# Earlier issue point for the first key chunks, and another order of the diagonal score blocks, in a fused attention and FFN kernel

## Chip, cores and metric

The kernel runs on all 8 cores of one Trainium2 chip. Each core works on two of the 16 sequences and exchanges nothing with the others. The metric is the device time of the slowest core in microseconds (us).

## What is computed

For x of shape (16, 4096, 1024) in float32, with weights of width 1024 and an FFN of width 4096:

```python
xn = layernorm(x)
Q = xn @ Wq + bq;  K = xn @ Wk + bk;  V = xn @ Wv + bv
S_ = tril(einsum('bqd,bkd->bqk', Q, K)) / sqrt(1024)
A = softmax(S_, axis=2)                       # masked places hold 0, not -inf
attn = einsum('bqk,bql->bql', A, V)           # k is summed over A alone: row sum of A times V[q]
h = gelu(einsum('bsd,fd->bsf', xn, ternary(W1)) + b1)
ffn = einsum('bsf,df->bsd', h, ternary(W2)) + b2
return x + attn + ffn
```

The second einsum of the attention keeps the query index on both sides, so V at the query's own place is scaled by the sum of its softmax row. The kernel still computes all scores, takes their exponentials and adds these up.

## The kernel before

**Tiling.** A super block (`sup`) has 256 rows, a pair `u` has two of them, 512 rows. A sequence has 8 pairs (`gp` is 0 to 7), a core has 16 pairs. The main order per core is: the attention of pair 0, the preparation of the ternary weights, and then for each u from 1 the FFN of the two blocks of pair u-1, with loads of x between them, followed by the attention of pair u. The last two FFN calls close the program.

**How order is kept.** An emitter writes one list of instructions for each engine and for the SP and POOL queues; each list runs strictly in the order of emission. It remembers who last wrote and who last read each named buffer, and puts a semaphore wait on an instruction where one is needed. All instructions are issued by one helper, so the profile puts them all at line 704; groups are told apart by their tiles.

**Attention of a pair** (`emit_attn_pair`). First 16 transposes per block (`ps_qk` from `xnbf`), then the Q and K projections, 128 matmuls of 256 columns each, alternating between the two banks of `ps_qk`; ScalarE adds the bias and writes `qt` and `ktcur`. POOL writes `ktcur` to `kthbm` in HBM for later pairs. Older keys are read back in chunks of 512 keys: chunk c goes into half c % 2 of `ktbuf`, with two DMAs on the SP queue that share a semaphore and so run one behind the other. Chunks 0 and 1 are issued ahead of the loop over chunks, chunk c+2 behind the matmuls of chunk c. There are gp such chunks.

Scores of the four groups of 128 queries (`qp` 0 to 3) have a PSUM bank each: qp 0 and 1 the two banks of `ps_s`, qp 2 and 3 the two banks of `ps_qk`. For each chunk each group takes 8 matmuls of 512 columns; behind each group ScalarE takes the exponentials with a row sum (`term`: an ACTIVATE into `dump` and an accumulator read), and only then is the bank free.

Behind the chunks come the keys of the pair itself. The **strips** are the full blocks left of the diagonal: qp 1 has one of 128 columns, qp 2 one of 256, qp 3 one of 256 and one of 128, in the same bank. The **diagonal** blocks are 128x128, one for each qp: 8 matmuls, then VectorE multiplies with the triangle mask into the single buffer `msk`, then ScalarE takes the exponentials of `msk`. The next mask product can't overwrite `msk` before that. Last, 16 small VectorE instructions form the row factors `rr` (`emit_rfinal`).

**FFN of a block** (`emit_ffn`). `emit_h(0)` writes bank 0 of `ps_qk` and `emit_h(1)` bank 1, with 8 matmuls of 256 columns each (`xnt`, `w1t_sb`); ScalarE applies GELU into `hT`. `emit_v(0)` writes both banks of `ps_s` (two matmuls with the bias row `bvb2` and 16 with `wv_sb`). Then 32 steps of `emit_o2` add into the banks of `ps_o2a` and `ps_o2b`, interleaved with further `emit_h`, while chunks of the second weight matrix are streamed into `w2buf` through the SP queue.

Of the kernel before, what the change touches and what calls it, by code (L numbers as in the profile page):

```python
# [16 lines left out]
NJ = 8  # L17
# [84 lines left out]
def build_program(nc, B, SEQ):  # L102
    NST = SEQ // 256
# [18 lines left out]
    kthbm = nc.dram_tensor("kthbm", [B * NST * 8 * 128, 256], BF16, kind="Internal")  # L122
# [6 lines left out]
    def sb(name, shape, dt):  # L129
        return ctx.enter_context(nc.sbuf_tensor(name, shape, dt))  # L130
# [9 lines left out]
    ktbuf = sb("ktbuf", [128, 2 * 4096], BF16)  # L140
# [39 lines left out]
    s_kt = [em.sem("s_kt0"), em.sem("s_kt1")]  # L180
# [10 lines left out]
    DMA = em.dma  # L191
# [25 lines left out]
    for w_hh, w_ss, key in ((wq_h, wq_sb, "wq"), (wk_h, wk_sb, "wk"), (wv_h, wv_sb, "wv")):  # L217
# [3 lines left out]
            writes=[key])  # L221
# [167 lines left out]
    def emit_ln_finish(sup):  # L389
        p = sup % 2  # L390
        for i in range(2):
            buf = xld[:, p * 2048 + i * 1024:p * 2048 + (i + 1) * 1024]
            bkey = f"xld{p}{i}"
            mean, meank = slot(f"mean{i}_{p}")
            rstd, rstdk = slot(f"rstd{i}_{p}")
            E("vector", "tensor_scalar",
              (xnbf[:, i * 1024:(i + 1) * 1024], buf, mean, rstd, ALU.subtract, ALU.mult),
              reads=[bkey, meank, rstdk], writes=[f"xnbf:{i}"])
            E("vector", "tensor_copy",
              (xbfres[:, p * 2048 + i * 1024:p * 2048 + (i + 1) * 1024], buf),  # L400
              reads=[bkey], writes=[f"xbfres:{p}:{i}"])
# [23 lines left out]
    def emit_attn_pair(u):  # L425
        NPB = NST // 2
        b, gp = divmod(u, NPB)
        pp = u % 2
        cbase = pp * 48

        for half in range(2):
            sup = 2 * u + half
            if half == 1:
                emit_ln_finish(sup)
            p = sup % 2
            xntv = xnt[:, p * 2048:(p + 1) * 2048]
            for i in range(2):
                grp = []
                for j in range(NJ):
                    grp.append(("transpose",  # L440
                                (psqk_bf[:, i * 1024 + j * 128:i * 1024 + (j + 1) * 128],
                                 xnbf[:, i * 1024 + j * 128:i * 1024 + (j + 1) * 128],
                                 ident[:]), {}))
                E("tensor", None, None, group=grp,
                  reads=[f"xnbf:{i}", "ident"], writes=[f"psqk:{i}"])
                E("vector", "tensor_copy",
                  (xntv.rearrange("p (j c) -> p j c", j=NJ)[:, :, i * 128:(i + 1) * 128],
                   psqk_bf[:, i * 1024:(i + 1) * 1024].rearrange("p (j c) -> p j c", j=NJ)),
                  reads=[f"psqk:{i}"], writes=[f"xnt:{p}"])

        for wsb, wkey, bias_sb, bias_key, dest, destkey in (
                (wq_sb, "wq", bql, "bql", qt, "qt"),
                (wk_sb, "wk", bkl, "bkl", ktcur, "ktcur")):
            for mj in range(NJ):
                bank = mj % 2
                grp = []
                for half in range(2):
# [9 lines left out]
                  reads=[wkey, "xnt:0", "xnt:1"], writes=[f"psqk:{bank}"])  # L467
# [4 lines left out]
                  reads=[f"psqk:{bank}", bias_key], writes=[destkey])  # L472

        for half in range(2):
# [4 lines left out]
                reads=["ktcur"], writes=[f"kthbm:{b}:{2 * gp + half}"])  # L479

        nch = gp

        def load_ktchunk(c):
            cb = c % 2
            for gg in range(2):
                kb = (b * NST + 2 * c + gg) * 8 * 128
                DMA("sync", s_kt[cb],
                    ktbuf[:, cb * 4096:(cb + 1) * 4096].rearrange(
                        "p (j gg c) -> p gg j c", j=NJ, gg=2)[:, gg],
                    kthbm.ap()[kb:kb + 1024, :].rearrange("(j p) c -> p j c", p=128),  # L490
                    reads=[f"kthbm:{b}:{2 * c + gg}"],
                    writes=[f"ktbuf:{cb}"])

        for c in range(min(nch, 2)):
            load_ktchunk(c)

        state = [{"n": 0} for _ in range(4)]

        def term(qp, src_ap, src_keys, width):
            st = state[qp]  # L500
            idx = st["n"]
            st["n"] += 1
            cs = css[:, cbase + qp * 12 + idx:cbase + qp * 12 + idx + 1]
            csk = f"css:{pp}:{qp}:{idx}"
            dpar = em_dump_next()
            E("scalar", "activation",
              (dump[:, dpar * 1024:dpar * 1024 + width], src_ap, AF.Exp),
              {"scale": 1.0 / 32.0, "accum_out": cs},
              reads=src_keys, writes=[f"dump:{dpar}", csk])
# [4 lines left out]
        for c in range(nch):  # L514
            cb = c % 2
            for qp in range(4):
# [3 lines left out]
                for j in range(NJ):  # L520
# [5 lines left out]
                  reads=["qt", f"ktbuf:{cb}"], writes=[bkey_ps])  # L526
                term(qp, ps, [bkey_ps], 512)
            if c + 2 < nch:
                load_ktchunk(c + 2)
        for qp in range(1, 4):  # L530
            rem = qp * 128
            start = 0
            while rem > 0:
                w = min(256, rem)
                pst, off, bkey_ps = SB4[qp]
                ps = pst[:, off:off + w]
                grp = []
                for j in range(NJ):
                    grp.append(("matmul",
                                (ps, qt[:, j * 512 + qp * 128:j * 512 + (qp + 1) * 128],  # L540
                                 ktcur[:, j * 512 + start:j * 512 + start + w]),
                                {"start": j == 0, "stop": j == NJ - 1}))
                E("tensor", None, None, group=grp, reads=["qt", "ktcur"], writes=[bkey_ps])
                term(qp, ps, [bkey_ps], w)
                start += w
                rem -= w
        for qp in range(4):
            pst, off, bkey_ps = SB4[qp]
            ps = pst[:, off:off + 128]
            grp = []  # L550
            for j in range(NJ):
                grp.append(("matmul",
                            (ps, qt[:, j * 512 + qp * 128:j * 512 + (qp + 1) * 128],
                             ktcur[:, j * 512 + qp * 128:j * 512 + (qp + 1) * 128]),
                            {"start": j == 0, "stop": j == NJ - 1}))
            E("tensor", None, None, group=grp, reads=["qt", "ktcur"], writes=[bkey_ps])
            mv = msk[:, 0:128]
            E("vector", "tensor_tensor", (mv, ps, trilm[:], ALU.mult),
              reads=[bkey_ps, "trilm"], writes=["msk"])
            term(qp, mv, ["msk"], 128)  # L560
# [111 lines left out]
    emit_ln_stats(1)  # L672
    emit_ln_finish(0)
    emit_attn_pair(0)
    if NSUP > 2:
        emit_x_loads(2)
    emit_prep()
    for u in range(1, NP):
        emit_ffn(2 * u - 2)
        if 2 * u + 1 < NSUP:  # L680
            emit_x_loads(2 * u + 1)
        emit_ln_finish(2 * u)
        emit_ffn(2 * u - 1)
        if 2 * u + 2 < NSUP:
            emit_x_loads(2 * u + 2)
        emit_attn_pair(u)
# [67 lines left out]
```

How the kernel before makes its waits and increments, by code:

```python
        def go(eng):  # L698
            for waits, group, (s, amt) in lst:
                for ws, wv in waits:
                    eng.wait_ge(ws.h, wv)
                last = None
                for method, args, kwargs in group:
                    last = getattr(eng, method)(*args, **kwargs)
                if last is not None and s is not None:
                    last.then_inc(s.h, amt)
```

## Time and profile before

| | |
|---|---|
| median of 3 runs | 3740.52 us (3739.89 to 3742.42) |
| profiled execution, time | 3740.14 us |
| profiled execution, span of the slowest core (core 4) | 3738.6 us |
| spans of the 8 cores | 3694.5 to 3738.6 us |
| TensorE matmul busy, core 4 | 3151.8 us (84%) |
| ScalarE busy | 1153.8 us (31%) |
| VectorE busy | 559.7 us (15%) |

A view of waits lists who was idle and what ended the idle time. A timeline lists instructions in order of time, with neighbours of one kind merged into a row: start, duration, engine, line, operation, output and inputs, count, and in brackets the idle time ahead of it and its releaser. The end of a matmul in it lies some 0.17 us behind the start of the next one on the same engine, because matmuls are pipelined; where a group's length on the engine matters, start is subtracted from start.

### The profile page before, as it was taken

How to read it: one execution, taken by the hardware profiler on the slowest of the kernel's cores; microseconds unless marked ns; L12 is line 12 of the kernel's file. 1: busy time of each engine (PE TensorE's matmuls, PEld its weight loads, DVE VectorE, ACT ScalarE, POOL GpSimd, SP SyncE). 2: the span in 40 equal slices, each digit the busy share in tenths (PEclk: the TensorE clock that was granted, in tenths of full speed). 3: DMA queues.
4: the chain of work that ended last, by engine and by line, in shares of the span. 5: the costliest groups of instructions: out<-in, count | busy, mean ns of one | idle time of the engine just before them, and what ended most of it. 6: DMA issues, size and time to landing. Idle time of an engine off the chain costs nothing.

```text
span 3738.6 us, 57447 instructions; the slowest of 8 cores (3694.5 to 3738.6 us)
## 1 busy us (share of the span) xinstructions
PE 3151.8 (84%) x21214; PEld 2054.3 (55%) x21512; DVE 559.7 (15%) x1036; ACT 1153.8 (31%) x2414; POOL 91.4 (2%) x119
## 2 busy tenths in 40 slices
PE   2221598989898989989889898989898989989998
PEld 2121356665566565655646656666566565656655
DVE  1143311111110110102001111111110110101000
ACT  1443223232323323232322323232323323332332
POOL 0001000000000000000000000000000000000000
PEclk9655699999999999999999999999999999999999
DMA  6667542434343333433334242424343333434334
GB/s 125 214 226 244 162 150 96 153 96 147 102 142 123 130 124 95 159 108 129 116 101 158 93 147 94 153 91 153 101 141 124 130 125 99 162 100 136 111 111 140
DMA packets 298513, 496.67 MB, mean 133 GB/s; under 512 B 14596, under 2 KB 129284, under 8 KB 294150
## 3 DMA queue, kind: packets, MB, share of 16 engines
q1 hardware_dynamic: 278998, 427.97, 35.3%
q0 software_dynamic: 19248, 65.02, 5.8%
q8 instruction: 183, 3.00, 0.3%
q14 instruction: 84, 0.69, 0.1%
HBM read 440.50 MB, written 58.72 MB: 134 GB/s over the span
## 4 chain that ended last, share of the span: by engine, by line
PE 71%; DMA 18%; DVE 4%; issue 3%; ACT 3%; SPq 0%; DVEq 0%; ACTq 0%; POOL 0%; POOLq 0%
PE ps_qk L704 38%; PE ps_s L704 11%; PE ps_o2a L704 11%; PE ps_o2b L704 10%; DMA w2buf<-w2t 7%; DMA ktbuf<-kthbm 4%; DMA outst<-w 2%; ACT dump L704 1%; DMA xld<-x 1%; ACT ktbuf L704 1%; DMA xld<-w 1%; DMA w2t<-ktbuf 1%; DVE ktbuf L704 1%; DVE xnbf L704 1%; DVE xnt L704 1%
## 5 line engine op out<-in xcount | busy, mean ns | idle before, releaser
L704 PE MATMUL ps_qk<-xnt,w1t_sb 128*128 128x256 bf16 x8192 | 1060.7, 273 | 22.0 <-DVE msk L704 18.1
L704 PEld LDWEIGHTS ps_qk<-xnt,w1t_sb 128*128 128x128 bf16 x8192 | 800.5, 98 | 327.9 <-issue 26.2
L704 ACT ACTIVATE hT<-ps_qk,b1l 128x256 bf16<-128x256 f32 x1024 | 481.3, 473 | 1528.1 <-PE ps_qk L704 1527.7
L704 PE MATMUL ps_o2a<-w2buf,hT 128*128 128x512 bf16 x1952 | 589.2, 379 | 53.8 <-DMA w2buf<-w2t 47.4
L704 PE MATMUL ps_o2b<-w2buf,hT 128*128 128x512 bf16 x1952 | 589.6, 380 | 5.0
L704 PEld LDWEIGHTS ps_o2b<-w2buf,hT 128*128 128x128 bf16 x2048 | 200.0, 98 | 242.7 <-issue 1.1
L704 PE MATMUL ps_qk<-xnt,wq_sb 128*128 128x256 bf16 x2048 | 260.8, 296 | 18.3 <-DVE xnt L704 18.3
L704 PEld LDWEIGHTS ps_o2a<-w2buf,hT 128*128 128x128 bf16 x2048 | 188.7, 98 | 115.7 <-issue 94.2
L704 PEld LDWEIGHTS ps_qk<-xnt,wq_sb 128*128 128x128 bf16 x2048 | 216.2, 106 | 62.7 <-issue 22.1
L704 DVE TENSOR_SCALAR sts<-sts 128x1 f32<-128x1 f32 x192 | 29.0, 152 | 1463.0 <-ACT dump L704 1454.5
L704 PE MATMUL ps_s<-ktbuf,qt 128*128 128x512 bf16 x872 | 206.5, 389 | 42.7 <-DMA ktbuf<-kthbm 41.3
L704 PE MATMUL ps_s<-wv_sb,xnt 128*128 128x512 bf16 x960 | 228.8, 380 | 10.3 <-issue 10.0
L704 PE MATMUL ps_qk<-xnt,wk_sb 128*128 128x256 bf16 x2048 | 226.2, 273 | 0.0
L704 PEld LDWEIGHTS ps_qk<-xnt,wk_sb 128*128 128x128 bf16 x2048 | 200.4, 98 | 23.2
L704 PE MATMUL ps_qk<-ktbuf,qt 128*128 128x512 bf16 x878 | 201.6, 379 | 0.9
L704 PE MATMUL ps_qk<-ident_sb,xnbf 128*128 128x128 bf16 x512 | 50.2, 266 | 153.7 <-DVE xnbf L704 153.6
L704 ACT ACTIVATE qt<-ps_qk,bql 128x512 bf16<-128x512 f32 x128 | 87.9, 687 | 289.1 <-PE ps_qk L704 289.1
L704 PEld LDWEIGHTS ps_s<-ktbuf,qt 128*128 128x128 bf16 x896 | 87.9, 100 | 154.7 <-issue 61.6
L704 PE MATMUL ps_qk<-ident_sb,ktbuf 128*128 128x128 bf16 x512 | 59.7, 309 | 127.3 <-DVE ktbuf L704 90.3
L704 DVE TENSOR_TENSOR msk<-ps_s,trilm_sb 128x128 f32<-128x128 f32 x32 | 9.3, 291 | 1008.7 <-PE ps_s L704 998.3
L704 PEld LDWEIGHTS ps_s<-wv_sb,xnt 128*128 128x128 bf16 x1024 | 89.8, 98 | 120.0 <-issue 29.5
L704 PEld LDWEIGHTS ps_qk<-ktbuf,qt 128*128 128x128 bf16 x896 | 87.6, 98 | 105.7
(66 smaller groups left out, 1638.0 us busy)
## 6 DMA issues: line engine op xcount, KB each, us to landing
w2buf<-w2t SPq DMA_DIRECT2D x512, 512.0 KB, 3.8
ktbuf<-kthbm SPq DMA_DIRECT2D x112, 512.0 KB, 4.5
xld<-x SPq DMA_DIRECT2D x64, 512.0 KB, 5.2
outst<-w SPq DMA_DIRECT2D x32, 1024.0 KB, 5.4
xld<-w SPq DMA_DIRECT2D x32, 1024.0 KB, 5.7
out<-outst POOLq DMA_DIRECT2D x64, 512.0 KB, 3.3
kthbm<-ktcur POOLq DMA_DIRECT2D x32, 512.0 KB, 3.8
w2t<-ktbuf POOLq DMA_DIRECT2D x16, 512.0 KB, 5.3
```

What stands on the lines that cost most here:

```text
L704: last = getattr(eng, method)(*args, **kwargs)
```

## The change

The first two key chunks are issued at the head of `emit_attn_pair` instead of just ahead of the loop over chunks. The strips are emitted in the order qp 2, 3, 1 instead of 1, 2, 3, and the diagonal blocks in the order 2, 3, 0, 1 instead of 0, 1, 2, 3. Banks, sizes and counts of all instructions stay.

```diff
@@ emit_attn_pair
         cbase = pp * 48
 
+        nch_pre = gp
+        for c in range(min(nch_pre, 2)):
+            cb = c % 2
+            for gg in range(2):
+                kb = (b * NST + 2 * c + gg) * 8 * 128
+                DMA("sync", s_kt[cb],
+                    ktbuf[:, cb * 4096:(cb + 1) * 4096].rearrange(
+                        "p (j gg c) -> p gg j c", j=NJ, gg=2)[:, gg],
+                    kthbm.ap()[kb:kb + 1024, :].rearrange("(j p) c -> p j c", p=128),
+                    reads=[f"kthbm:{b}:{2 * c + gg}"],
+                    writes=[f"ktbuf:{cb}"])
+
         for half in range(2):
@@
-        for c in range(min(nch, 2)):
-            load_ktchunk(c)
-
         state = [{"n": 0} for _ in range(4)]
@@
-        for qp in range(1, 4):
+        for qp in (2, 3, 1):
             rem = qp * 128
@@
-        for qp in range(4):
+        for qp in (2, 3, 0, 1):
             pst, off, bkey_ps = SB4[qp]
             ps = pst[:, off:off + 128]
```

## Rows read from the trace of the kernel before

**Rows 1.** The page: span of the cores, and busy time by engine.

```profile
span 3738.6 us, 57447 instructions; the slowest of 8 cores (3694.5 to 3738.6 us)
...
PE 3151.8 (84%) x21214; PEld 2054.3 (55%) x21512; DVE 559.7 (15%) x1036; ACT 1153.8 (31%) x2414; POOL 91.4 (2%) x119
```

**Rows 2.** View of waits, core 4: total us, times, longest us.

```profile
PE ps_o2a L704 <- DMA w2buf<-w2t: 47.4, 55, 2.9
PE ps_s L704 <- DMA ktbuf<-kthbm: 41.3, 20, 3.6
...
PE ps_qk L704 <- DVE msk L704: 18.1, 15, 1.3
...
PE ps_qk L704 <- ACT dump L704: 14.4, 16, 1.0
```

**Rows 3.** Timeline of the SP queue, pair 15, from 3492 to 3520 us.

```profile
3491.55 11.60 SPq L704 DMA_DIRECT2D ktbuf<-kthbm  x4
```

**Rows 4.** Timeline, head of the attention of pair 15.

```profile
3506.92 16.24 PE L704 MATMUL ps_qk<-xnt,wq_sb 128*128 128x256 bf16 x128 [1.12 <-DVE xnt L704]
...
3523.00 14.14 PE L704 MATMUL ps_qk<-xnt,wk_sb 128*128 128x256 bf16 x128
...
3537.19 3.40 PE L704 MATMUL ps_s<-ktbuf,qt 128*128 128x512 bf16 x15
...
3553.32 3.61 PE L704 MATMUL ps_s<-ktbuf,qt 128*128 128x512 bf16 x16 [2.37 <-DMA ktbuf<-kthbm]
```

**Rows 5.** Timeline, strips of pair 15 and the first diagonal blocks.

```profile
3590.99 0.61 PE L704 MATMUL ps_s<-ktcur,qt 128*128 128x128 bf16 x8
3591.30 0.60 ACT L704 ACTIVATE dump<-ps_qk 128x512 bf16<-128x512 f32 x1 [1.04 <-PE ps_qk L704]
...
3591.79 0.19 ACT L704 ACTIVATION_READ_ACCUMULATOR dump<-ps_qk 128x1 f32 x1
...
3593.49 0.38 ACT L704 ACTIVATE dump<-ps_qk 128x256 bf16<-128x256 f32 x1 [0.40 <-PE ps_qk L704]
3593.77 0.19 ACT L704 ACTIVATION_READ_ACCUMULATOR dump<-ps_qk 128x1 f32 x1
...
3594.22 0.61 PE L704 MATMUL ps_qk<-ktcur,qt 128*128 128x128 bf16 x8 [0.88 <-ACT dump L704]
...
3594.66 1.06 PE L704 MATMUL ps_s<-ktcur,qt 128*128 128x128 bf16 x16
```

**Rows 6.** Timeline, mask products of pair 15 and start of the FFN.

```profile
3595.38 0.29 DVE L704 TENSOR_TENSOR msk<-ps_s,trilm_sb 128x128 f32<-128x128 f32 x1 [88.71 <-PE ps_s L704]
...
3596.32 0.29 DVE L704 TENSOR_TENSOR msk<-ps_s,trilm_sb 128x128 f32<-128x128 f32 x1 [0.65 <-ACT dump L704]
...
3597.81 1.98 PE L704 MATMUL ps_qk<-xnt,w1t_sb 128*128 128x256 bf16 x16 [1.20 <-DVE msk L704]
...
3598.21 0.29 DVE L704 TENSOR_TENSOR msk<-ps_qk,trilm_sb 128x128 f32<-128x128 f32 x1 [0.65 <-ACT dump L704]
...
3599.72 0.38 PE L704 MATMUL ps_s<-bvb,ones_sb 1*128 1x512 bf16 x1
...
3600.36 0.84 ACT L704 ACTIVATE hT<-ps_qk,b1l 128x256 bf16<-128x256 f32 x2
...
3601.82 0.16 DVE L704 TENSOR_TENSOR rr<-sts 128x1 f32<-128x1 f32 x1
...
3604.02 0.60 PE L704 MATMUL ps_o2a<-bvb,ones_sb 1*128 1x512 bf16 x2
```

**Rows 7.** Timeline of PE, pair 8 (gp = 0, no chunks).

```profile
2101.64 0.61 PE L704 MATMUL ps_s<-ktcur,qt 128*128 128x128 bf16 x8 [0.98 <-ACT ktcur L704]
...
2108.45 1.98 PE L704 MATMUL ps_qk<-xnt,w1t_sb 128*128 128x256 bf16 x16 [1.20 <-DVE msk L704]
2110.37 0.39 PE L704 MATMUL ps_s<-bvb,ones_sb 1*128 1x512 bf16 x1
```

**Rows 8.** Timeline, first instruction of the preparation behind pair 0.

```profile
112.14 1.89 ACT L704 ACTIVATE ktbuf<-outst 128x2048 bf16<-128x2048 f32 x1
```

## Prediction

> **What bounds the kernel now.** I read the page's busy times first: the matmuls take 3151.8 of 3738.6 us, no other engine is above a third [rows 1]. So time moves only where TensorE's idle time or its count of matmuls moves, and the change touches no count. Next the view of waits, TensorE's lines [rows 2]. Four of them bear on the change: 41.3 us in 20 waits for key chunks, 18.1 us in 15 waits of `emit_h(0)` for a mask product (1.2 us at each of the 15 attention phases that an FFN follows), 14.4 us in 16 waits for an exponential (0.9 us each, the second strip block of qp 3), and 47.4 us in 55 waits for `w2buf`, which nothing here edits. Then the timelines of pair 15, the SP queue's [rows 3] and the engines' [rows 4 to 6], to see what stands ahead of each wait; then pair 8 and pair 0, which have no chunks [rows 7, 8].
>
> **Part one, the earlier issue point.** Only an instruction that passes others on its own queue moves. Between the new place and the old one the function emits TensorE, VectorE and ScalarE work and two DMAs on POOL, but nothing on SP. The waits that a load needs (the writer of its `kthbm` rows, the last reader of its half of `ktbuf`, its own semaphore) all belong to earlier pairs, so they are the same at both places. SP's list and TensorE's waits on it should come out unchanged. The trace agrees that there is nothing to win: the first four loads of pair 15 are dispatched from 3491.55 to 3503.15 [rows 3]. The second load of each chunk waits until the first has landed, so 11.6 us with two such waits in it means some 5 us for a load, and the last lands near 3508. Their first reader starts at 3537.19 with no wait [rows 4]. The wait of 2.37 us comes at 3553.32, the third chunk, whose loads can't be issued before chunk 0 is used up. That wait stays. Cost and gain: 0. What covers the first loads is the two projections, 30 us [rows 4]; without that cover a pair with chunks would pay the 10 us of two loads in a row, but the edit leaves it.
>
> On the DMA side the Trainium skill says, in DMA: Bandwidth & Descriptors, section Rules for kernel authors, to issue a DMA early and wait for its semaphore late. Taken for this edit it would promise part of the 41.3 us, giving some 3699 us at the best; by the rows, the loads that are moved are early already and the sum gets nothing.
>
> **Part two, the new order of strips and diagonal blocks.** I write the schedule of pair 15 anew with durations of its own rows. Lengths on TensorE, start to start: 8 matmuls of 128 columns 0.44 (3590.99 to 3591.43), 8 of 256 columns 0.87 (14.14 us for 128 is 0.109 each) [rows 4, 5]. From the end of a group to its exponential 0.31 (the last chunk group ends at 3590.99, its ACTIVATE starts at 3591.30). From the end of an accumulator read to the matmul that it frees 0.26 (3593.96 to 3594.22) [rows 5]. From the end of a diagonal group to its mask product 0.28 (the first ends at 3595.10). The mask products follow each other at 0.94, as each waits for the exponential of the one before in the single `msk`; 0.26 lies between a mask product's end and the matmul that it frees [rows 6].
>
> Before: strips from 3590.99, a stall of 1.05 in start-to-start terms ahead of 3594.22 (0.88 in the waits), four diagonal groups to 3596.43. `emit_h(0)` needs bank 0 of `ps_qk`, so the third mask product, and starts at 3597.81, a stall of 1.38. `emit_h(1)` waits some 0.1 for the fourth. `emit_v(0)` starts at 3599.72 [rows 6].
>
> After: qp 2 takes bank 0 from 3590.99 to 3591.86. The first block of qp 3 needs bank 1, whose 512-wide exponential ends at 3591.98; with 0.26 it starts at 3592.24. This is a new wait of 0.38, since qp 1's block no longer stands between. It ends at 3593.11; its exponential needs 0.32 + 0.28 + 0.19 + 0.26 = 1.05, as before, so the second block starts at 3594.16 and ends at 3594.60. Then qp 1 to 3595.04, diagonal 2 to 3595.48. The mask products start at 3595.76, which is 0.38 later than before, and the other diagonal groups end by about 3596.9 (diagonal 3 may wait under 0.1 for its bank, behind which nothing on the path hangs). `emit_h(0)` needs only the first mask product (done 3596.05) and `emit_h(1)` the second (3596.99), so both run without a wait, 3596.87 to 3598.61. What is late next is `emit_v(0)`: its one group writes both banks of `ps_s`, so it waits for the fourth mask product, 3595.76 + 3 x 0.94 + 0.29 + 0.26 = 3599.13. So the 1.2 us wait is not saved whole: of 1.38 + 0.1, a new 0.38 at the strips and 0.5 ahead of `emit_v(0)` are given back. Gain 3599.72 - 3599.13 = 0.59 us for a pair with chunks.
>
> Behind that point all is hidden: ScalarE's table load and GELU, at 3600.36 to 3601.20 now, come 0.38 later, and their reader starts at 3604.02 - 0.59 = 3603.4, so 1.8 us remain; the row factors, ready at 3601.98 now, come at 3602.4, while their first user waits for the end of `emit_v(0)`, after 3603 [rows 6]. The w2 loads follow the key loads on SP and are issued as before.
>
> Pair 8 has no chunk ahead of its strips, so there is no 0.38. In it the first strip starts at 2101.64 and `emit_v(0)` at 2110.37, 8.73 later; the chain of masks begins 2.43 ahead of 2108.45, at 4.38 from the start, in both orders alike, and `emit_v(0)` then stands at 4.38 + 3.37 = 7.75: gain about 0.95 [rows 7]. Pair 0 is followed by the preparation, whose first ScalarE instruction stands at 112.14 right behind the last exponential of the masks [rows 8]; that chain ends at the same time in both orders: gain 0.
>
> **Sum.** 14 pairs x 0.59 = 8.3, pair 8 gives 0.95, pair 0 nothing: 9.2 us. The profiled execution has 3738.6 of span and 3740.14 of time; minus 9.2 is 3730.9. The median of the runs shown is 0.4 above that execution, so 3731.3 us. Bounds of what no row shows directly: each new wake-up (three instead of two that cost) may need another 0.05 to 0.1, which makes 0.45 a pair with chunks and 7 us in all; if the mask chain does not hold `emit_v(0)` back, the gain is that of `emit_h(1)`, 3598.76 - 3597.74 = 1.02 a pair and 15.5 us in all. I take 0.59, since each piece of it is a gap seen within the same 14 us.
>
> **Rivals.** Within 0.2% (7.5 us; about what a measurement of this kernel can tell from no change): the gain is real but smaller, or the DMA waits swallow it. For it: the cores' spans of 3694.5 to 3738.6 [rows 1] show that cores with the same work differ by 44 us, and the 47.4 us of w2 waits [rows 2] can shift by a few microseconds; against it, the three runs differ by only 2.5 us. It gives 3733 to 3739, typically 3736.
>
> The earlier loads pay after all: if all 41.3 us of key waits fell away beside the sum above, 3690 us; if only a third, 3717. Against it stands that the moved loads never had a waiter.
>
> Slower: the clock. The head of pair 15 shows the price of a fall: the Q projection takes 16.24 us for the 128 matmuls that take 14.14 for K, 2.1 us more, behind a long idle stretch [rows 4]. If the new sequence of short waits (0.38, 1.05, 0.5) brought such a fall, 15 joins would cost 31 us against 9 gained: 3762 us. It eats the gain from one fall in three or four joins on (9.2 of 31), and makes the kernel slower by over the bound from one in two. Against it: the present stalls of 1.05 and 1.38 leave the matmuls behind them at full pace (16 of 256 columns in 1.98 us [rows 6]) and the new ones are shorter. The Trainium skill, TensorE: Matmul & The Clock Gate, section A second HAM failure mode: psum-queue depth-cycling, says that small idle gaps between groups that cycle through banks can make the clock swing; by it the 3762 would hold, by the rows at this join nothing happens.
>
> **Chances.** 74% my mechanism with 0.45 to 1.02 a pair (3724.5 to 3733.5), a small part of which ends just under the bound; 20% the small or swallowed gain; 2% the key waits; 4% slower (clock, or a worse phase against the other cores' transfers). That makes faster 0.72, same 0.24, slower 0.04. The range 3723 to 3738 takes in both ends of my mechanism and most of the second case.
>
> **What would show it.** Right: SP's issue times relative to the phase as before; waits for key chunks again near 41 in some 20; "ps_qk waits for msk" gone from TensorE's waits and in its place `ps_s` waiting for msk, 15 times some 0.35 (0.52 less the 0.17 by which a matmul's end overlaps the next start); "ps_qk waits for ACT dump" grown from 14.4 by 14 x 0.2 (0.38 less 0.17) for the new strip wait; `emit_v(0)` at 8.1 instead of 8.73 from the first strip matmul. Wrong: first strip of qp 3 waiting over 0.8, a granted clock under 1.00 at the join, or key waits well under 41.

## The result and the profile after

Over 42 runs of each kernel the changed one has a median of 3733.07 us and the one before 3742.29 us, 9.2 us apart. In some executions of either kernel the cores of one die or both show a lower granted clock and take longer (here 16 of the 42 before and 9 of the 42 after, all above 3800 us), so the other runs alone, with medians of 3739.6 and 3730.1 us, give the ratio here and the ratios and mean-core differences below. It is 0.9979, with a 95% interval of 0.9970 to 0.9989: a gain of some 4 to 11 us, outside the scatter but at the edge of the 0.2% that was named as the bound.

The page after: span, and busy time by engine. The span of the slowest core went from 3738.6 to 3731.5 us [rows 1].

```profile
span 3731.5 us, 57779 instructions; the slowest of 8 cores (3681.2 to 3731.5 us)
...
PE 3178.7 (85%) x21512; PEld 2055.8 (55%) x21512; DVE 562.7 (15%) x1036; ACT 1155.1 (31%) x2414; POOL 89.2 (2%) x119
```

The larger matmul count than in [rows 1] is no extra work: some matmul records are missing from the trace of before, while the weight loads are 21512 in both.

The view of waits after, TensorE's lines on core 1 (total us, times, longest us):

```profile
PE ps_s L713 <- DVE sts L713: 134.4, 17, 66.8
...
PE ps_o2a L713 <- DMA w2buf<-w2t: 49.3, 59, 2.9
PE ps_s L713 <- DMA ktbuf<-kthbm: 38.4, 18, 3.7
...
PE ps_qk L713 <- ACT dump L713: 14.1, 16, 1.0
PE ps_qk L713 <- PE ps_qk L713: 3.1, 14, 0.3
```

The line "ps_qk waits for msk" of [rows 2] is gone. Two new ones stand in its place: 14 waits of 0.22 us put down to `ps_qk` itself (the first block of qp 3, in the 14 pairs with chunks), and 15 more waits of `ps_s` on VectorE, put down to a small instruction (`sts`) that follows the fourth mask product, where the prediction had expected the name `msk`. The key waits are where they were.

The SP queue after, around pair 15, and TensorE's first reader of these loads:

```profile
3482.32 10.86 SPq L713 DMA_DIRECT2D ktbuf<-kthbm  x4
```

```profile
3528.66 3.62 PE L713 MATMUL ps_s<-ktbuf,qt 128*128 128x512 bf16 x16
```

The timeline of pair 15 after, from the first strip matmul to the GELU of the FFN:

```profile
3584.32 1.04 PE L713 MATMUL ps_qk<-ktcur,qt 128*128 128x256 bf16 x8
3584.64 0.60 ACT L713 ACTIVATE dump<-ps_qk 128x512 bf16<-128x512 f32 x1 [1.04 <-PE ps_qk L713]
3585.13 0.19 ACT L713 ACTIVATION_READ_ACCUMULATOR dump<-ps_qk 128x1 f32 x1
...
3585.57 1.03 PE L713 MATMUL ps_qk<-ktcur,qt 128*128 128x256 bf16 x8 [0.22 <-PE ps_qk L713]
...
3587.48 0.61 PE L713 MATMUL ps_qk<-ktcur,qt 128*128 128x128 bf16 x8 [0.88 <-ACT dump L713]
...
3589.09 0.29 DVE L713 TENSOR_TENSOR msk<-ps_qk,trilm_sb 128x128 f32<-128x128 f32 x1 [91.61 <-PE ps_qk L713]
...
3590.20 1.91 PE L713 MATMUL ps_qk<-xnt,w1t_sb 128*128 128x256 bf16 x16
...
3591.92 0.29 DVE L713 TENSOR_TENSOR msk<-ps_s,trilm_sb 128x128 f32<-128x128 f32 x1 [0.65 <-ACT dump L713]
...
3592.50 0.37 PE L713 MATMUL ps_s<-bvb,ones_sb 1*128 1x512 bf16 x1 [0.39 <-DVE sts L713]
...
3594.08 0.84 ACT L713 ACTIVATE hT<-ps_qk,b1l 128x256 bf16<-128x256 f32 x2
...
3596.79 0.60 PE L713 MATMUL ps_o2a<-bvb,ones_sb 1*128 1x512 bf16 x2
```

From the first strip matmul, the second block group now starts at 1.25, the mask products at 4.77, `emit_h(0)` at 5.88 and `emit_v(0)` at 8.18. Before, these last three were at 4.39, 6.82 and 8.73 [rows 5, 6]. GELU still ends 1.9 us ahead of the group that reads it.

**A finer ruler.** The time of the slowest core scatters by some microseconds through transfers. So I cut TensorE's timeline of each core into three kinds of stretch: the **join** (from the first strip matmul of a pair to `emit_v(0)`, pairs 1 to 15; TensorE waits for no transfer in it), the **FFN** (from there to the next transposes, pairs 1 to 14) and the **head** (transposes to first strip matmul, pairs 2 to 15). The sums for the eight cores of one execution, in us, mean and range:

| kernel | join | FFN | head |
|---|---|---|---|
| before | 131.7 (131.5 to 132.1) | 1848.7 (1835 to 1864) | 990.9 |
| changed | 122.6 (122.5 to 122.8) | 1845.9 (1826 to 1864) | 988.1 |

The join is 9.1 us shorter, and in either kernel its sums differ by at most 0.6 us between cores. In the FFN the cores differ by 28 us before and 38 us after.

### The profile page after: what moved, and what is told of

It reads as the page before. It is cut to its first block, busy times and chain, and to the rows that moved or that the text cites. A ratio compares the mean times of both kernels' runs of the same rounds, so it can differ in the third digit from the quotient of the medians.

```text
span 3731.5 us, 57779 instructions; the slowest of 8 cores (3681.2 to 3731.5 us)
## 1 busy us (share of the span) xinstructions
PE 3178.7 (85%) x21512; PEld 2055.8 (55%) x21512; DVE 562.7 (15%) x1036; ACT 1155.1 (31%) x2414; POOL 89.2 (2%) x119
## 4 chain that ended last, share of the span: by engine, by line
PE 70%; DMA 19%; DVE 4%; ACT 3%; issue 3%; SPq 0%; DVEq 0%; ACTq 0%; POOL 0%; POOLq 0%
PE ps_qk L713 37%; PE ps_s L713 11%; PE ps_o2a L713 11%; PE ps_o2b L713 10%; DMA w2buf<-w2t 8%; DMA ktbuf<-kthbm 4%; DMA outst<-w 2%; DMA xld<-x 2%; ACT dump L713 2%; DMA w2t<-ktbuf 1%; DMA xld<-w 1%; ACT ktbuf L713 1%; DVE ktbuf L713 1%; DVE xnbf L713 1%; DVE xnt L713 1%
## 5 line engine op out<-in xcount | busy, mean ns | idle before, releaser
L713 PE MATMUL ps_o2a<-w2buf,hT 128*128 128x512 bf16 x2048 | 610.1, 379 | 50.4 <-DMA w2buf<-w2t 49.3
L713 PE MATMUL ps_o2b<-w2buf,hT 128*128 128x512 bf16 x2048 | 610.3, 380 | 0.0
L713 PE MATMUL ps_s<-wv_sb,xnt 128*128 128x512 bf16 x1024 | 243.3, 380 | 0.0
L713 DVE TENSOR_TENSOR msk<-ps_qk,trilm_sb 128x128 f32<-128x128 f32 x32 | 9.3, 292 | 1013.3 <-PE ps_qk L713 1002.9
```

The source lines that it names most:

```text
L713: last = getattr(eng, method)(*args, **kwargs)
```

## The experiments

Each table row below has the ratio to the kernel before on the same chip; "mean core" is the difference to it of the mean span over all eight cores, with a 95% interval from the scatter between runs; join and head are sums as above, left empty where the profiled execution is not one of the runs that are compared.

| kernel | ratio (95%) | mean core, us | join | head |
|---|---|---|---|---|
| loads alone | 1.0012 (0.9997 to 1.0028) | +2.1 ± 2.7 | 131.5 | 991.3 |
| strips alone | 1.0020 (1.0002 to 1.0038) | +7.6 ± 2.5 | 138.4 | 988.7 |
| diagonal alone | 0.9994 (0.9973 to 1.0014) | -6.7 ± 4.2 | 119.2 | 986.4 |
| change + two masks | 0.9953 (0.9933 to 0.9972) | -15.4 ± 3.1 | 115.7 | 987.3 |
| whole strip | 0.9910 (0.9888 to 0.9932) | -29.9 ± 4.3 | | |
| whole strip, two masks | 0.9914 (0.9895 to 0.9934) | -33.3 ± 4.1 | 98.1 | 990.2 |
| parallel halves | 0.9883 (0.9861 to 0.9905) | -40.9 ± 3.7 | 131.4 | 950.2 |
| the last two together | 0.9795 (0.9770 to 0.9820) | -73.3 ± 4.4 | 98.2 | 951.8 |
| change, again | 1.0000 (0.9975 to 1.0024) | -4.9 ± 5.2 | 122.7 | 988.3 |
| diagonal alone, again | 0.9990 (0.9972 to 1.0007) | -7.5 ± 3.3 | | |
| late loads (one run) | 3882.3 us | | | |

**Loads alone.** The diff is the change without its two lines on order.

> The first key chunks are issued at the new place, strips and diagonal blocks stay in the order of before. Theory (the early loads are no move on the SP queue, so they do nothing): time as before, ratio 1.000 within the measurement; key waits of TensorE near 41 us in some 20; emit_v(0) 8.73 us behind the first strip matmul. Rival (the loads pay a part): ratio 0.998 or lower and key waits clearly under 38 us.

The lists of instructions with their waits are the same as before on all five queues, line for line, and so is the join. What its time shows is therefore the scatter of this measurement: +2 us on the mean core for no difference at all. The key waits, and the wait of `emit_h(0)` as before:

```profile
PE ps_s L713 <- DMA ktbuf<-kthbm: 42.5, 20, 4.8
...
PE ps_qk L713 <- DVE msk L713: 18.0, 15, 1.2
```

**Strips alone.**

```diff
-        for qp in range(1, 4):
+        for qp in (2, 3, 1):
```

> Only the strips in the order 2, 3, 1, diagonal blocks 0 to 3 as before. Theory (the strip order costs a new wait of 0.38 us for bank 1 of ps_qk and gains nothing): in pairs with chunks the mask products start 0.38 later, emit_h(0) at 7.20 instead of 6.82 from the first strip matmul, emit_v(0) at 9.11 instead of 8.73; 5.3 us slower in all, ratio 1.0014, which the time can hardly resolve but the timeline can. Rival (both new orders share the gain): emit_v(0) under 8.73 and a ratio under 1.

The timeline of pair 15 in it:

```profile
3601.54 1.04 PE L704 MATMUL ps_qk<-ktcur,qt 128*128 128x256 bf16 x8
...
3602.79 1.03 PE L704 MATMUL ps_qk<-ktcur,qt 128*128 128x256 bf16 x8 [0.22 <-PE ps_qk L704]
...
3606.53 0.61 PE L704 MATMUL ps_s<-ktcur,qt 128*128 128x128 bf16 x8 [0.33 <-ACT dump L704]
...
3610.78 0.39 PE L704 MATMUL ps_s<-bvb,ones_sb 1*128 1x512 bf16 x1
```

`emit_v(0)` is at 9.24 from the first strip matmul, 0.13 later than expected: besides the new strip wait, diagonal 1 now follows its own strip and waits for that exponential, which pushes the second mask product by 0.13. The join sum grew by 6.7 us. Beside the old diagonal order the strip order is a loss.

**Diagonal alone.**

```diff
-        for qp in range(4):
+        for qp in (2, 3, 0, 1):
```

> Only the diagonal blocks in the order 2, 3, 0, 1, strips 1, 2, 3 as before. Theory: the mask chain starts at 4.39 from the first strip matmul as before, emit_v(0) waits for its fourth product at 4.39 + 3.37 = 7.76 instead of 8.73, with a wait of 0.5 of diagonal 3 for its bank hidden under the chain; 0.97 a pair, 14.5 us in all, ratio 0.9961, better than the whole change by 5 us. Rival (the strip order is needed for the gain, since diagonal 3 now follows its own strip's exponential at once): emit_v(0) at 8.18 or later, ratio 0.998 or above.

> Only the diagonal order again, since its earlier time (0.9994, interval 0.9973 to 1.0014) and its timeline (emit_v(0) at 7.90 instead of 8.73 from the first strip matmul, 0.83 a pair) disagree. Theory (the earlier time was a scatter of transfers): 12 us less than before, ratio 0.9967, 2 to 3 us less than the whole change, also in the mean over cores. Rival (leaving the strips in the old order costs elsewhere what the join gains): no faster than the whole change, ratio 0.998 or above.

> The changed kernel itself, beside the next run on one chip. Theory: ratio to before 0.9975 to 0.998 for the slowest core, 9 to 10 us less for the mean over the eight cores.

The timeline of pair 15 in the profile of the first of these runs:

```profile
3572.74 0.61 PE L704 MATMUL ps_s<-ktcur,qt 128*128 128x128 bf16 x8
...
3577.35 0.61 PE L704 MATMUL ps_qk<-ktcur,qt 128*128 128x128 bf16 x8 [0.33 <-ACT dump L704]
...
3580.64 0.37 PE L704 MATMUL ps_s<-bvb,ones_sb 1*128 1x512 bf16 x1
```

The join is 119.2 us, 12.5 less than before (0.83 a pair; the missing 0.14 against the expected 0.97 is again a mask product pushed by a diagonal group, here diagonal 3, that waits for its own strip). So at the join this kernel beats the changed one by 3.4 us. The two orders don't add up: alone they give 12.5 and -6.7, together 9.1, so beside the new diagonal order the strip order costs only 3.4.

The whole times don't follow. The expected 0.9961 and 0.9967 came out as 0.9994 and 0.9990, and the mean core gained 6.7 ± 4.2 and 7.5 ± 3.3 us; both intervals end short of the 12.5 of the join, so the scatter between runs, as far as it is counted, doesn't explain the gap. The rival, that something elsewhere takes back a part, is not excluded. The one profile that can be compared doesn't show it: FFN 1849.9 us against 1848.7 before, head 986.4 against 990.9. The changed kernel, run beside it, missed its expectation too: 1.0000 against 0.9979 over its 42 runs, and 4.9 ± 5.2 us on the mean core against the expected 9 to 10, with a join sum of 122.7 beside 122.6 in its first profile. Whether "diagonal alone" is the faster in whole time stays open, and so does where its missing 5 us are.

**Change and two mask buffers.**

```diff
-            mv = msk[:, 0:128]
+            mv, mkey = ((msk[:, 0:128], "msk"), (xnbf[:].bitcast(F32)[:, 0:128], "xnbf:0"))[qp % 2]
             E("vector", "tensor_tensor", (mv, ps, trilm[:], ALU.mult),
-              reads=[bkey_ps, "trilm"], writes=["msk"])
-            term(qp, mv, ["msk"], 128)
+              reads=[bkey_ps, "trilm"], writes=[mkey])
+            term(qp, mv, [mkey], 128)
```

> The whole change, and the mask products alternate between two buffers (msk, and a float32 view of xnbf, which is free at that time). Theory (the chain over the single msk holds emit_v(0) back): products follow at some 0.45 instead of 0.94, emit_v(0) at 7.7 instead of 8.18 from the first strip matmul, 6.5 us less than the change, ratio to before 0.996. Rival (emit_v(0) is held by something else, such as ScalarE or the load of the bias row): emit_v(0) stays at 8.18 and the ratio at 0.998.

In its timeline `emit_v(0)` starts with no wait, 7.73 from the first strip matmul, and the fourth mask product stands 1.52 behind the first instead of 2.83:

```profile
3573.88 1.04 PE L713 MATMUL ps_qk<-ktcur,qt 128*128 128x256 bf16 x8
...
3578.65 0.29 DVE L713 TENSOR_TENSOR msk<-ps_qk,trilm_sb 128x128 f32<-128x128 f32 x1 [89.97 <-PE ps_qk L713]
...
3580.17 0.29 DVE L713 TENSOR_TENSOR xnbf<-ps_s,trilm_sb 128x128 f32<-128x128 f32 x1 [0.16 <-DVE msk L713]
...
3581.61 0.39 PE L713 MATMUL ps_s<-bvb,ones_sb 1*128 1x512 bf16 x1
```

The join falls by 6.9 us more, to 115.7. That shows that the chain over one `msk` holds back 7 of the 16 us that the join gives with both.

**The stall that both orders keep.** The two blocks of qp 3 share a bank, and both kernels pay 1.05 us between them. One group of 384 columns removes it:

```diff
-                w = min(256, rem)
+                w = min(384, rem)
@@
-        for qp in range(4):
+        for qp in (2, 0, 3, 1):
```

> Loads as before; the strip of qp 3 is one group of 384 columns instead of 256 and 128, and the diagonal blocks go 2, 0, 3, 1; one mask buffer. Theory: the stall of 1.05 between the two blocks of qp 3 is gone, the first mask product starts at 3.34 from the first strip matmul instead of 4.39, and emit_v(0), behind the fourth, at 6.7 to 6.9 instead of 8.73; 1.8 to 2.0 a pair and 1 us at pair 0, some 29 us in all, ratio 0.992. Rival (the saving at the join is given back in the FFN, by w2 waits that grow): emit_v(0) earlier as said, but w2 waits up by 10 us or more and a ratio of 0.996 or above.

> The same with mask products alternating between two buffers. Theory: emit_v(0) no longer waits for the fourth product, it starts at 6.5 from the first strip matmul; 33 us less than before, ratio 0.991. Rival: no further gain over the kernel with one buffer.

30 and 33 us less on the mean core, where 29 and 33 were expected. On cores 4 to 7 of the first one's profile the first mask product is at 3.34 and `emit_v(0)` at 6.73, with a join sum of 101.3; in the second one `emit_v(0)` is at 6.50 and the join sum is 98.1. Those 3 us between them (one or two mask buffers) are too few for the times to tell.

**The key waits.** A semaphore for each half of a chunk, on the kernel before:

```diff
-    s_kt = [em.sem("s_kt0"), em.sem("s_kt1")]
+    s_kt = [[em.sem(f"s_kt{i}{g}") for g in range(2)] for i in range(2)]
@@ load_ktchunk
-                DMA("sync", s_kt[cb],
+                DMA("sync", s_kt[cb][gg],
@@
-                    writes=[f"ktbuf:{cb}"])
+                    writes=[f"ktbuf:{cb}:{gg}"],
+                    extra=[em.W[f"ktbuf:{cb}"]] + list(em.R[f"ktbuf:{cb}"].values()))
@@
-                  reads=["qt", f"ktbuf:{cb}"], writes=[bkey_ps])
+                  reads=["qt", f"ktbuf:{cb}:0", f"ktbuf:{cb}:1"], writes=[bkey_ps])
```

> Orders and issue places of before; the two DMAs of a key chunk have a semaphore each, so the second is no longer held until the first has landed. Theory (the 41 us of key waits come from loads of the third and later chunks, 8 us for two in a row against 6.9 us of matmuls to cover them): key waits of TensorE fall from 41 us to under 5, ratio 0.990. Rival (the loads are bound by bandwidth, so two at once take as long as two in a row): key waits stay above 25 us, ratio 0.996 or above.

The view of waits, and from the view of DMA issues the median time from issue to landing of one load (it was 4.5 us before):

```profile
PE ps_s L705 <- DMA ktbuf<-kthbm: 10.1, 12, 1.9
...
ktbuf<-kthbm SPq DMA_DIRECT2D x112, 512.0 KB, 6.8
```

Two loads at once take 6.8 us, two in a row took 9: slower for one, faster for the pair. Key waits fall from 41.3 to 10.1, not under 5 as expected; 6.8 us of loading against 6.9 us of matmuls leaves no margin, which fits.

The head sum fell by 41 us. On the mean of the eight cores the key waits fell from 42.2 to 9.2, 33 us of that. Another 7 us is the time that the matmuls over the chunks take outside the waits, 388.2 to 381.3 a core. There the granted clock falls behind some of the waits (last section): the share of the clock not granted, summed over this time, goes from 5.8 us to 0.2.

> Whole strip, diagonal blocks 2, 0, 3, 1, two mask buffers and a semaphore for each half of a key chunk. Theory (the two gains have different places and add up): 33 + 37 = 70 us less than before, ratio 0.981. Rival (TensorE then meets w2 waits instead): ratio 0.986 or above with w2 waits grown by 15 us or more.

This is the fastest version, ratio 0.9795, 73 us less on the mean core. The parts add up (33 + 41), and the w2 waits stay at 44.0 us.

**Late loads.**

```diff
-                    reads=[f"kthbm:{b}:{2 * c + gg}"],
+                    reads=[f"kthbm:{b}:{2 * c + gg}"] + (["ktcur"] if c < 2 else []),
```

> Orders of before; the loads of chunks 0 and 1 wait in addition for the last write of ktcur, so they are issued behind the projections, about 46 us later than before. Theory (in both kernels the first loads have their whole cover, and this shows what it hides): the first chunk's matmuls wait some 9 to 10 us in each of the 14 pairs with chunks, key waits from 41 to some 175 us, and a fallen clock behind each adds up to 2 us: 3740 + 135 to 165 us. Rival (the first loads were hardly covered, so lateness costs a few us a pair): under 3800 us.

The view of waits, and the first chunk of pair 15 (core 0):

```profile
PE ps_s L704 <- DMA ktbuf<-kthbm: 176.5, 33, 11.9
```

```profile
3678.71 5.38 PE L704 MATMUL ps_s<-ktbuf,qt 128*128 128x512 bf16 x15 [11.57 <-DMA ktbuf<-kthbm]
3683.92 3.62 PE L704 MATMUL ps_qk<-ktbuf,qt 128*128 128x512 bf16 x16
```

So the cover of the first loads is worth some 147 us on the slowest core (3882.3 in one run, against a median of 3735.5 before on that chip) and 158 on the mean core, and both kernels have all of it.

## Why the prediction was right, and where its steps missed

**The early loads do nothing: shown.** The lists are the same with and without them, the join too, and in the changed kernel the first four loads go out 46.3 us ahead of their first reader (3482.32 to 3528.66), against 45.6 before. The rule on early issue in the Trainium skill (DMA: Bandwidth & Descriptors, section Rules for kernel authors) is borne out by the late loads, some 147 us slower, but it had no hold on this edit, since the new place is the same one on the queue.

**The new waits: right in place and size.** The strip wait was forecast as 0.38, the second group starts 1.25 behind the first where 0.87 is its length. The mask chain starts 0.38 later, 4.77 against 4.39. `emit_v(0)` was forecast at 8.14 and is at 8.18, so a pair gives 0.55 instead of 0.59. Pair 8 was forecast to need 7.75 and needs 7.71 and 7.72 in the two executions of the changed kernel. The sum of the joins, 9.1 us, stands against a forecast of 9.2. At pair 0 nothing moved: from POOL's first write of `ktcur` to the first instruction of the preparation it is 7.60 us, against 7.56 before.

**The total: 3731.3 forecast, 3733.07 measured.** The measured gain agrees with the 9.2 that was summed: 7.9 us by the ratio, with an interval of 4 to 11, and 9.5 between the medians of 3739.6 and 3730.1. That the medians over all 42 runs differ by exactly 9.2 is luck, as they count the runs above 3800 us, of which the kernel before has more. The times alone couldn't confirm the pieces of the sum; the join does.

**What missed.** First, names: the waits of `ps_s` were expected under `msk` and stand under `sts`. For the new strip wait I expected it to make the line "ps_qk waits for ACT dump" grow, but the view puts it down to `ps_qk` itself, 3.1 us in 14 times. Only the exponential's accumulator read, ending 0.25 ahead of the restart (3585.32 to 3585.57), shows what it really was. Second, of the new orders I gave the sum, but not that one of the two lines is a loss: the diagonal order alone gives 12.5 us of join, and the strip order takes 3.4 of them back (6.7 beside the old diagonal order). Third, I called the third chunk's wait one that stays. For this edit it does; but I took the two loads in a row for a given, and they were the larger prize of the two.

**The rivals.** The clock did not fall at the join: the granted clock in the stretches of it and behind is 1.00, at pair 15 as shown here and in the 15 joins of all eight cores.

```profile
3584.30:3592.50 8.20, 6.72 (x82) 5.62 (x80) 1.35 (x6) 3.72 (x17) 0.00 (x0) 1.00 0.00 1
3592.50:3600.00 7.50, 7.50 (x37) 3.30 (x38) 3.34 (x16) 2.57 (x6) 0.00 (x0) 1.00 0.00 0
```

(Stretch, its length, busy time and count of PE, PEld, DVE, ACT and POOL, granted clock, DMA share, GB/s.) The waits of 0.2 to 0.9 us in them leave it there. The fall that the prediction took its price from has another history: in the 10 us ahead of that Q projection, from 3497 to 3507 us, TensorE was busy for only 3.15 us; of the idle time there [rows 4] shows the last 1.12. By the Trainium skill (TensorE: Matmul & The Clock Gate, section A second HAM failure mode: psum-queue depth-cycling) the kernel could have become slower; this trace doesn't bear it out at this join. The gain was not swallowed over the 42 runs, but it is small enough that ten runs can miss it, as the repeated run shows.

## What to carry to other kernels

A DMA moves only if it passes another instruction on its own queue; before costing an "earlier load", list what stands between the two places on that queue, and ask which load is really waited for. Where groups of work share banks and a small buffer, write the schedule out group by group: a new order that ends one wait starts others, and two lines of one edit can have opposite signs. For a gain of 0.2%, compare a stretch in which nothing waits for a transfer and that all cores repeat to 0.6 us in 130; the time of the slowest core took 42 runs to put the gain between 4 and 11 us. But such a stretch speaks for itself alone: with the diagonal order alone the whole time gained less than the join.

## What was not expected of the hardware

Behind waits for a key chunk the clock sometimes falls. In the changed kernel the wait of 2.41 us at pair 15 was followed by 16 matmuls in 5.09 us instead of 3.62, at a granted clock of 0.69 over that stretch:

```profile
3545.05 5.09 PE L713 MATMUL ps_s<-ktbuf,qt 128*128 128x512 bf16 x16 [2.41 <-DMA ktbuf<-kthbm]
...
3545.00:3550.00 5.00, 4.95 (x17) 1.96 (x18) 0.00 (x0) 0.69 (x2) 0.00 (x0) 0.69 0.58 172
```

In the kernel before the same wait, 2.37 us at the same place, was followed by 16 matmuls in 3.61 us [rows 4]. So a wait of this length costs either its own length or 1.5 us more. The fall is between the two levels 2.4 and 1.2 GHz, and TensorE was idle ahead of it. Over the eight cores before, 28 of the 93 waits for key chunks of more than 2 us are followed by a granted clock under 1.00 in the next 5 us, and none of the 57 shorter ones; after, 22 of 89 and none of 67. With a semaphore for each half, only 4 waits over 2 us are left, one of them with a fall, which goes with the 7 us saved outside the waits. What decides between the two outcomes isn't shown by these runs.
